# Seven block products in place of eight for x W^T, two tiles at a time

### What does this kernel compute?

```python
def _L0_cond_ref(x, embedding, W0, b0, W1, b1, W2, b2, weight, bias_k):
    h = jax.nn.gelu(embedding @ W0 + b0, approximate=False)
    h = jax.nn.gelu(h @ W1 + b1, approximate=False)
    att = jax.nn.softmax((h @ W2 + b2) / T, axis=-1)
    agg_w = jnp.einsum('bk,koi->boi', att, weight[..., 0])
    agg_b = att @ bias_k
    out = jnp.einsum('boi,bih->boh', agg_w, x) + agg_b[:, :, None]
    return out

def _L0_ffn_ref(x, W_base, b_base, W_router, A, B):
    logits = x_flat @ W_router.T
    probs = jax.nn.softmax(logits, axis=-1)
    topk_probs, topk_idx = jax.lax.top_k(probs, TOP_K)
    topk_probs = topk_probs / jnp.sum(topk_probs, axis=-1, keepdims=True)
    onehot = jax.nn.one_hot(topk_idx, NUM_EXPERTS, dtype=x.dtype)
    combine = jnp.einsum('nk,nke->ne', topk_probs, onehot)
    h = jnp.einsum('nd,erd->ner', x_flat, A)
    hw = h * combine[:, :, None]
    expert_out = jnp.einsum('ner,eor->no', hw, B) * SCALING
    base_out = x_flat @ W_base.T + b_base
    out = base_out + expert_out

x = x + _L0_ffn_ref(_L0_cond_ref(x, cond_128, ...), ...)
```

### What does the change do?

Two tiles are one unit. Their x is cut into four blocks (tile 0 or 1, left or right 512 of the contraction) and the wide matrix into four blocks of 512 x 580. The unit's z comes from seven products of blocks in place of eight, by the Winograd form of the Strassen identity. The seven right-hand blocks B11, B21, B22 and T1 to T4 (differences of blocks) are made at the start, split into high and low parts and kept on chip. The left-hand sums S1 to S4 are made per unit on VectorE, and every left-hand block is split like x was. A product is 4 chunks x 3 x 2 parts of 290 columns. Three products or partial sums are copied from PSUM to SBUF by ScalarE (sum1, sum3, sum2) and added to an accumulator by VectorE, which gives three of the four blocks of z; the fourth is read from PSUM. x_sb has two buffers where it had four, the xT load is 1 MB per unit, and the column sums are taken over five blocks (B11 twice).

```diff
--- before.py
+++ after.py
...
+B11, B21, T1, B22, T2, T3, T4 = range(7)
+PRODUCTS = 7
+AT = {"A11": 1, "A12": 2, "S2": 3, "S1": 4, "S3": 5, "S4": 6, "A22": 7}
+FIRST_AT = {"A11": 1, "A12": 2, "S1": 3, "S4": 4, "S2": 5, "S3": 6, "A22": 7}
+WEIGHT = {"A11": B11, "A12": B21, "S2": T2, "S1": T1, "S3": T3, "S4": B22, "A22": T4}
+SLOT = {"A11": 0, "A12": 1, "S2": 2, "S1": 3, "S3": 0, "S4": 1, "A22": 2}
+SLOTS = 4
+RAW = {"A11": 0, "A12": 1, "A21": 2, "A22": 3, "S2": 0, "S4": 1, "S3": 2}
+SUM_AT = {"S1": 1, "S3": 2, "S2": 3, "S4": 4}
...
+def accumulators(u):
+    return (0, 2) if u % 2 == 0 else (2, 0)
...
+            def product_part(bank, name, part, start, chunks=slice(0, CHUNKS)):
+                dst, cols, s, w = ps[:, bank + part, 0:PART], slice(part * PART, (part + 1) * PART), SLOT[name], WEIGHT[name]
+                for c in range(chunks.start, chunks.stop):
+                    rows, last = slice(c * P, (c + 1) * P), c == CHUNKS - 1
+                    first = start and c == 0
+                    nc.tensor.matmul(dst, x_hi[:, s, rows], w_hi[:, w, c, cols], start=first, stop=False,
+                                     skip_group_check=True)
+                    nc.tensor.matmul(dst, x_hi[:, s, rows], w_lo[:, w, c, cols], start=False, stop=False,
+                                     skip_group_check=True)
+                    mm = nc.tensor.matmul(dst, x_lo[:, s, rows], w_hi[:, w, c, cols], start=False, stop=last,
+                                          skip_group_check=True)
                 return mm
+            def product(bank, name, start):
+                for part in range(2):
+                    mm = product_part(bank, name, part, start)
+                mm.then_inc(product_mm, 1)
-            def z_piece(u, k):
-                for h in range(HALVES):
-                    mm = z_products(u, k, h)
-                mm.then_inc(z_mm, 1)
...
+            def column_sums(bank, w, start=False, stop=False):
+                for part in range(2):
+                    dst, cols = ps[:, bank + part, 0:PART], slice(part * PART, (part + 1) * PART)
+                    for c in range(CHUNKS):
+                        nc.tensor.matmul(dst, ones_r[:], w_hi[:, w, c, cols], start=start and c == 0, stop=False)
+                        mm = nc.tensor.matmul(dst, ones_r[:], w_lo[:, w, c, cols], start=False,
+                                              stop=stop and c == CHUNKS - 1)
+                if stop:
+                    mm.then_inc(col_mm, 1)
...
+            def mix_upper(u):
+                pe.wait_ge(mix_lo_done, tile_no(u, 0) + 1)
+                pe.wait_ge(z11_lo_done, u + 1)
+                mixed(0, 0).then_inc(ar_mm, 1)
+                pe.wait_ge(z12_lo_done, u + 1)
+                mixed(0, 1)
+                mixed(0, 2).then_inc(mixed_mm, 1)
+            def mix_lower(u):
+                pe.wait_ge(mix_lo_done, tile_no(u, 1) + 1)
+                pe.wait_ge(z22_lo_done, u + 1)
+                pe.wait_ge(out_done, tile_no(u, 0) + 1)
+                mixed(1, 0).then_inc(ar_mm, 1)
+                mixed(1, 1)
+                mixed(1, 2).then_inc(mixed_mm, 1)
...
+            column_sums(O_BANK, B11, start=True)
+            column_sums(O_BANK + 2, B11, start=True)
+            pe.wait_ge(agg_b_done, 2)
+            pe.wait_ge(x_lo_done, FIRST_AT["A12"])
+            pe.wait_ge(w_lo_done, SPLIT_AT[B21])
+            product(b, "A12", True)
+            column_sums(O_BANK, B21, stop=True)
+            pe.wait_ge(x_lo_done, FIRST_AT["S1"])
+            pe.wait_ge(w_lo_done, SPLIT_AT[T1])
+            column_sums(O_BANK + 2, T1)
+            pe.wait_ge(z11_summed, 1)
+            product(b, "S1", True)
+            pe.wait_ge(x_lo_done, FIRST_AT["S4"])
+            pe.wait_ge(w_lo_done, SPLIT_AT[B22])
+            pe.wait_ge(p5_saved, 1)
+            product(b, "S4", False)
+            column_sums(O_BANK + 2, B22, stop=True)
+            pe.wait_ge(x_lo_done, FIRST_AT["S2"])
+            pe.wait_ge(w_lo_done, SPLIT_AT[T2])
+            pe.wait_ge(p1_saved, 1)
+            product(a, "S2", False)
+            pe.wait_ge(x_lo_done, FIRST_AT["S3"])
+            pe.wait_ge(w_lo_done, SPLIT_AT[T3])
+            pe.wait_ge(u2_saved, 1)
+            product(a, "S3", False)
+            pe.wait_ge(x_lo_done, FIRST_AT["A22"])
+            pe.wait_ge(w_lo_done, SPLIT_AT[T4])
+            pe.wait_ge(z22_summed, 1)
+            product(a, "A22", False)
+            pe.wait_ge(col_sum_done, 2)
+            mix_upper(0)
+            pe.wait_ge(b_lo_done, 1)
+            def unit(u, par, last):
+                a, b = accumulators(par)
+                pe.wait_ge(z12_summed, u)
+                pe.wait_ge(x_lo_done, count(u, "A11"))
+                product(a, "A11", True)
+                pe.wait_ge(z21_lo_done, u)
+                pe.wait_ge(x_lo_done, count(u, "A12"))
+                product_part(b, "A12", 0, True)
+                transpose_hw(u - 1, 0)
+                product_part(b, "A12", 1, True).then_inc(product_mm, 1)
+                experts(u - 1, 0)
+                pe.wait_ge(p1_saved, u + 1)
+                pe.wait_ge(x_lo_done, count(u, "S2"))
+                product(a, "S2", False)
+                mix_lower(u - 1)
+                pe.wait_ge(z11_summed, u + 1)
+                pe.wait_ge(x_lo_done, count(u, "S1"))
+                product(b, "S1", True)
+                pe.wait_ge(u2_saved, u + 1)
+                pe.wait_ge(x_lo_done, count(u, "S3"))
+                product_part(a, "S3", 0, False)
+                transpose_hw(u - 1, 1)
+                product_part(a, "S3", 1, False).then_inc(product_mm, 1)
+                experts(u - 1, 1)
+                pe.wait_ge(p5_saved, u + 1)
+                pe.wait_ge(x_lo_done, count(u, "S4"))
+                product(b, "S4", False)
+                pe.wait_ge(z22_summed, u + 1)
+                pe.wait_ge(x_lo_done, count(u, "A22"))
+                product(a, "A22", False)
+                pe.wait_ge(out_done, tile_no(u - 1, 1) + 1)
+                mix_upper(u)
...
+            def save(dst, first, done):
+                nc.scalar.copy(dst[:], acc(first)).then_inc(done, 1)
...
+            def z12_high(u):
+                act.wait_ge(z12_summed, u + 1)
+                nc.scalar.copy(z_hi_right, sum2[:]).then_inc(z12_hi_done, 1)
...
+            def unit(u, par, last):
+                a, b = accumulators(par)
+                z21_high(u - 1, b)
+                act.wait_ge(s_made, u * 4 + SUM_AT["S2"])
+                x_high("S2")
+                x_high("S1")
+                z22_high(u - 1)
+                gate(u - 1, 0)
+                wait_row_bias_free(u - 1, 1, 0)
+                mix_high(u, 0)
+                bias_of(u - 1, 1, 0)
+                act.wait_ge(product_mm, count(u, "A11"))
+                save(sum1, a, p1_saved)
+                x_high("S3")
+                hwT_high(u - 1, 0)
+                act.wait_ge(s_made, u * 4 + SUM_AT["S4"])
+                act.wait_ge(product_mm, count(u, "A12"))
+                wait_row_bias_free(u - 1, 1, 1)
+                x_high("S4")
+                bias_of(u - 1, 1, 1)
+                act.wait_ge(product_mm, count(u, "S2"))
+                save(sum2, a, u2_saved)
+                x_high("A22")
+                act.wait_ge(mixed_mm, tile_no(u - 1, 1) + 1)
+                mix_high(u, 1)
+                gate(u - 1, 1)
+                act.wait_ge(product_mm, count(u, "S1"))
+                save(sum3, b, p5_saved)
+                hwT_high(u - 1, 1)
+                wait_row_bias_free(u, 0, 0)
+                z11_high(u)
+                bias_of(u, 0, 0)
+                if not last:
+                    act.wait_ge(xT_in, u * 16 + 16)
+                    act.wait_ge(product_mm, count(u, "S3"))
+                    x_high("A11")
+                if last:
+                    wait_row_bias_free(u, 0, 1)
+                    z12_high(u)
+                else:
+                    z12_high(u)
+                    act.wait_ge(product_mm, count(u, "S4"))
+                    wait_row_bias_free(u, 0, 1)
+                    x_high("A12")
+                bias_of(u, 0, 1)
...
+            def make_s1(u):
+                nc.vector.tensor_tensor(raw("S1"), raw("A21"), raw("A22"), ALU.add).then_inc(s_made, 1)
+            def make_s3(u):
+                dve.wait_ge(s_made, u * 4 + SUM_AT["S1"])
+                nc.vector.tensor_tensor(raw("S3"), raw("A11"), raw("A21"), ALU.subtract).then_inc(s_made, 1)
+            def make_s2(u):
+                dve.wait_ge(s_made, u * 4 + SUM_AT["S3"])
+                nc.vector.tensor_tensor(raw("S2"), raw("S1"), raw("A11"), ALU.subtract).then_inc(s_made, 1)
+            def make_s4(u):
+                dve.wait_ge(s_made, u * 4 + SUM_AT["S2"])
+                nc.vector.tensor_tensor(raw("S4"), raw("A12"), raw("S2"), ALU.subtract).then_inc(s_made, 1)
+            def add_acc(dst, first, done):
```

(259 more changed lines are left out.)

585 lines of the change are left out of this document (304 added, 281 removed).

### What does the profiler show before the change?

The page is one execution under the profiler, slowest core; times in us unless marked ns, Lnnn a source line. Parts: engine busy times, 40 slices in busy tenths (PEclk is TensorE's granted clock), DMA queues, the critical chain, the costliest instruction groups (busy, mean ns, idle before and its releaser), DMA issues.

```text
span 1046.1 us, 16536 instructions
## 1 busy us (share of the span) xinstructions
PE 1030.5 (99%) x5897; PEld 1023.6 (98%) x5897; DVE 448.7 (43%) x1168; ACT 279.3 (27%) x534; POOL 400.4 (38%) x200
## 2 busy tenths in 40 slices
PE   5999999999999999999999999999999999999998
PEld 4999999999999999999999999999999999999997
DVE  4544344344344344344344344344344343443442
ACT  5322222222222222222222222222222222222221
POOL 1534334334244244244244243343343343343340
PEclk9999999999999999999999999999999999999999
DMA  6733233233233232232232232332331332332311
GB/s 208 283 118 112 73 123 108 76 123 104 80 123 102 83 123 94 91 123 85 99 123 82 103 123 81 103 123 76 108 120 70 117 111 74 123 105 79 123 41 41
DMA packets 41706, 111.24 MB, mean 106 GB/s; under 512 B 13504, under 2 KB 16576, under 8 KB 41568
## 3 DMA queue, kind: packets, MB, share of 16 engines
q1 hardware_dynamic: 41696, 111.11, 30.5%
HBM read 75.30 MB, written 35.65 MB: 106 GB/s over the span
## 4 chain that ended last, share of the span: by engine, by line
PE 98%; ACT 1%; POOL 0%; DMA 0%; DVE 0%; DVEq 0%; issue 0%
PE ps L290 26%; PE ps L291 26%; PE ps L292 26%; PE ps L317 9%; PE ps L310 3%; PE ps L312 3%; PE ps L311 3%; PE ps L398 1%; POOL w_lo L190 0%; DMA small_sb<-in_small 0%; ACT w_hi L407 0%; PE ps L304 0%; PE ps L305 0%; PE ps L322 0%; DVE w_lo L190 0%; ACT L447 0%
## 5 line engine op out<-in xcount | busy, mean ns | idle before, releaser
L290 PE MATMUL ps<-w_hi,x_hi 128*128 128x388 f32 (+1 forms) x1536 | 526.5, 343 | 3.5 <-POOL w_lo L190 2.7
L291 PE MATMUL ps<-w_lo,x_hi 128*128 128x388 f32 (+1 forms) x1536 | 521.9, 340 | 0.0
L292 PE MATMUL ps<-w_hi,x_lo 128*128 128x388 f32 (+1 forms) x1536 | 521.0, 339 | 0.0
L516 POOL TENSOR_TENSOR x_sb<-x_sb,row_bias 128x1024 f32<-128x1024 f32 x64 | 153.9, 2404 | 602.2 <-ACT row_bias L420 602.1
L557 DVE TENSOR_TENSOR z_lo<-ps,z_hi 128x388 fp32r<-128x388 f32 (+1 forms) x192 | 107.6, 560 | 504.4 <-ACT z_hi L417 504.4
L290 PEld LDWEIGHTS ps<-w_hi,x_hi 128*128 128x128 f32 x1536 | 289.5, 188 | 8.5 <-issue 3.1
L291 PEld LDWEIGHTS ps<-w_lo,x_hi 128*128 128x128 f32 x1536 | 289.7, 189 | 0.0
L292 PEld LDWEIGHTS ps<-w_hi,x_lo 128*128 128x128 f32 x1536 | 289.6, 189 | 0.0
L417 ACT CAST z_hi<-ps 128x388 fp32r<-128x388 f32 (+1 forms) x192 | 92.4, 481 | 642.1 <-PE ps L292 642.1
L513 POOL TENSOR_TENSOR x_sb<-x_sb,bias_out 128x1024 f32<-128x1024 f32 x64 | 153.4, 2397 | 0.0
L552 DVE TENSOR_TENSOR x_lo<-xT_sb,x_hi 128x1024 fp32r<-128x1024 f32 x64 | 124.1, 1938 | 0.5 <-ACT x_hi L410 0.5
(11 more groups left out here) (69 smaller groups left out, 511.9 us busy)
## 6 DMA issues: line engine op xcount, KB each, us to landing
xT_sb<-in_xT SPq DMA_DIRECT2D x64, 512.0 KB, 3.4
x_sb<-in_x SPq DMA_DIRECT2D x64, 512.0 KB, 4.3
result<-x_sb SPq DMA_DIRECT2D x64, 512.0 KB, 2.6
w_stage<-in_wide SPq DMA_DIRECT2D x4, 776.0 KB, 7.8
agg_w_rows<-agg_w SPq DMA_DIRECT2D x1, 2048.0 KB, 13.5
mix<-agg_w_rows SPq DMA_DIRECT2D x120, 16.0 KB, 2.9
w_stage<-in_wide SPq DMA_DIRECT2D x2, 768.0 KB, 7.2
bias_out<-in_b_base SPq DMA_DIRECT2D x1, 512.0 KB, 6.8
```

The costliest lines, as they stand in the source:

```text
L290: nc.tensor.matmul(dst, x_hi[:, u, rows], w_hi[:, c, columns(k)], start=c == 0, stop=False)
L291: nc.tensor.matmul(dst, x_hi[:, u, rows], w_lo[:, c, columns(k)], start=False, stop=False)
L292: mm = nc.tensor.matmul(dst, x_lo[:, u, rows], w_hi[:, c, columns(k)], start=False, stop=c == DC - 1)
L516: nc.gpsimd.tensor_tensor(x_sb[:, s, :], x_sb[:, s, :], row_bias[:], ALU.add).then_inc(x_biased, 1)
```

### How fast was the old version?

| what | before |
|---|---|
| median of 3 runs | 1048.66 us (1048.63 to 1048.76) |
| profiled execution, time / span | 1048.31 us / 1046.1 us |
| PE (matmul) busy | 1030.5 us, 99% of the span, 5897 instructions |
| PEld (weight load) busy | 1023.6 us, 98% |
| DVE busy | 448.7 us, 43% |
| ACT busy | 279.3 us, 27% |
| POOL busy | 400.4 us, 38% |
| PE idle from 13 to 35 us | 2.71 us of the 22, mean granted clock 0.92 |
| last expert block of TensorE starts | 1040.98 us |

### What was predicted before the run?

The prediction took TensorE to bound the kernel, busy for 1030.5 of 1046.1 us. It summed 1048.7 - 81 (31 shorter units) + 8 (first unit) + 12 (end) = 988 us, range 970 to 1028.

### Did it help?

Change in run time: -1.6%.

The changed kernel takes 1032.19 us (median of 4 runs, 1030.77 to 1032.59) where the kernel before takes 1048.64 us beside it. The ratio is 0.9837, with a 95% interval of 0.9824 to 0.9850: faster by 16 us, where 61 were forecast. The measured time lies outside the range of 970 to 1028 us.

A forecast was written before the change was run, and what follows sets the result against it.

The forecast's parts named there:

- the length of a unit of two tiles: Time per two tiles in mid-kernel: 31.6 - 2.6 = 29.0 us, saving about 81 us over the 31 units after the first.
- The cost of a matmul: On TensorE: distance between starts, columns at 2.4 GHz plus some 15 ns; about 0.136 us for 290 columns, weight load not limiting.
- The saving of TensorE's own work: Per two tiles: 144 matmuls removed (25.4 us), 168 of 290 columns added (22.8 us), the rest of TensorE's work unchanged.
- It fits, but in a chain: VectorE's work of about 24 us fits a 29 us unit, chained as accumulator, sum, high, low, mix.
- The rate of VectorE: VectorE's added work priced by 1.94 us for 1024 elements and 0.96 us for 776 from PSUM.
- The two ends: First unit about 8 us more for weight differences, splits and column sums; the end about 12 us more.
- the reason given: At the kernel's end, the second tile's mix, routing and experts follow the first's with no products to hide them.
- The way to the slower side: VectorE's queue reaches sums late; TensorE waits some 3 us per unit, partly repeated at half clock: about 1075 us; slower 0.11.

### Why was the prediction wrong?

The prediction of 988 us (970 to 1028) failed in one step, the length of a unit of two tiles (forecast 29.0 us, measured 30.4 us); the direction held. Its sum had no term for time in which TensorE waits for VectorE.

- **The cost of a matmul held.** It took the distance between starts, columns at 2.4 GHz plus 15 ns, and forecast 0.136 us for 290 columns; they start 0.135 us apart at a granted clock of 1.00. The 188 ns records of the weight loads did not become the limit.
- **The saving of TensorE's own work held.** With GpSimd's additions cut to one column (which leaves most of the biases out), TensorE was never idle from 100 to 900 us and a unit took 28.8 us, against 29.0 forecast and 31.6 before.
- **"It fits, but in a chain" was the step that failed.** It set VectorE's work (24 us forecast, 25.1 us measured a unit: 413.27 of 500 us busy, unit 30.37 us) against the length of a unit and took it as hidden. What counts is what VectorE does at the moment the last product that z12 (one of the four blocks of z) needs is done. There it was at three operations for the next unit, 4.45 us in all, because GpSimd was adding at the same time. The sum for z12 came 2.6 us late, TensorE waited 1.28 us in the unit looked at and 36.5 us in all, and a unit took 30.4 us. Moving two of the three operations behind the sum, with nothing else changed, brought the kernel to 992.0 us, 40 us less, with VectorE busy for 81% of the span as before the move. This wait is the main cause of the missing gain: the mean unit fell from 30.4 to 29.1 us, and those 40 us are nearly the whole error of 1032.2 - 988 = 44.
- **The rate of VectorE was an average of two rates.** The 1.94 us for 1024 columns was read as the price of such an operation. In the kernel before, the records of it run from 1.21 to 2.69 us; in the changed kernel 512 columns take 0.68 us while GpSimd is idle and up to 1.79 us beside it. The mean gives the busy time roughly (8.0 us a unit for the low parts of x, 6.8 forecast) and says nothing of the moment that matters. That GpSimd is the cause was shown by cutting its additions to one column: every record of these low parts fell to 0.68 to 0.70 us and the kernel to 979.1 us, with the order of the changed kernel. The Trainium skill, GPSIMD Engine Reference, section Specifications, says that GpSimd's SBUF interfaces are shared with VectorE, with contention for VectorE instructions with two SBUF inputs. By that the slow ones should be these and not those that read PSUM, and the trace agrees: the addition of 776 columns from PSUM took 0.947 to 0.957 us in all its 64 records, with GpSimd busy or idle.
- **The two ends were sized about right as a sum.** 8 us for the first unit and 12 for the end were forecast. The trace gives 10.4 us for the end, and what remains of the measured time leaves about 12 for the first unit. That the first unit came out 4 us too short and the end 2 us too long, and nearly cancelled, was luck. From 35 to 100 us the granted clock was 0.89 and not 1.00 as before, which the forecast did not name; with GpSimd's additions cut the first unit's mix ended 4.7 us earlier. No run took the rest apart. The end was long for the reason given: 3.39 us of waiting for the routing, then experts at half the clock, then a wait for the first tile's result ahead of the second tile's mix.
- **The way to the slower side named the right mechanism at the wrong size.** "VectorE's queue reaches each sum late, TensorE waits some 3 us per unit, partly repeated at half clock" was given as an outcome of about 1075 us. The late sum is what happened, at 1.3 us a unit and without a fall of the clock in mid-kernel. With one more operation of 512 columns ahead of that sum the fall came too: the wait grew from 36.5 to 49.4 us, the granted clock was 0.50 seven times for some 3.4 us just after the wait, and the kernel took 1053.8 us and was slower than before. The range left this mechanism no room at its true size.

So 31 units that save 1.24 us each give 38 us, the ends take 22 back, and 16 us remain.

### What carries over to other kernels?

When products are traded for sums on another engine, do not compare that engine's busy time with the period; write down its queue at the moment when each result that TensorE needs comes free, and keep work for later ahead of it as short as the slack behind it. Price those operations at the slow end of their records if GpSimd may be running, not at their mean. Here TensorE's work fell by 2.8 us a unit, and the place of one sum in one queue took back 1.3 us of it.

### What did the runs show of the hardware?

An operation of VectorE with two SBUF operands can take more than twice as long beside GpSimd: 0.68 against 1.77 us for 512 columns, 0.75 against 1.85 us for the 580 columns of a low part of z. The records look as if the two took turns, an operation at a time. In the changed kernel GpSimd adds from 525.56 to 526.85 us; VectorE's block sum S2, begun at 525.59 us, ends at 527.40 us, 0.55 us after GpSimd, where it takes 0.68 us alone. 30 us earlier the turn fell the other way: VectorE's S2 took its 0.69 us from 495.39 us on, and GpSimd's addition, begun at 495.36 us, 1.86 us where it takes 1.3 alone. So the slow time is about one's own plus the rest of the other's. That is read from the records; no run was made to test it. What the runs did show is that cutting GpSimd's additions to one column makes every slow record of 512 or 580 columns fast, and that the addition of 776 columns with one operand in PSUM is not slowed in any of its 64 records (0.947 to 0.957 us).

A matmul of 290 columns with a weight load of its own kept 0.135 us between starts, although each load is recorded at 190 ns.

Short waits of TensorE can cost more than their length. With one more operation ahead of the sum, seven waits of 1.79 to 1.90 us were each followed by some 3.4 us at a granted clock of 0.50, in which matmuls of 290 columns started 0.242 us apart. Other waits as long, up to 1.97 us, were not followed by a fall.
